# The later images' loads held until half of the votes has landed, the vote-check loads held until z's scale is known, and four small reorderings on TensorE

## The diff under test

Five edits. (1) SyncE waits for the third of the six vote parts before it issues `w_rho`, images 4 to 7 and all that follows. (2) The piece loads that waited for the Hough products of group 1 wait for `zaff`, the scale and shift of z's batch norm. (3) The third term of image 3's convolution over rho stands behind the spread of group 1. (4) The nine steps of `conv_y` are dealt out anew: 1 before the first aggregation, 2 and 3 behind the two aggregations and 3 behind the back projection (before: 2, then 1, then 1 and 3, then 2). (5) In the second layer, one of the four bias matmuls stands where one matmul that only keeps the clock up stood.

```diff
-WARM_START, WARM_SPREAD, WARM_V, WARM_NORM, WARM_L1 = 4, 2, 3, 6, (1, 2)
+WARM_START, WARM_SPREAD, WARM_V, WARM_NORM, WARM_L1 = 4, 2, 3, 6, 2
-Y_FIRST, Y_STATS, Y_LAST, Y_BACK = 2, (1, 1), 3, 2
+Y_FIRST, Y_STATS, Y_BACK = 1, (2, 3), 3
...
                     sp.dma_start(half_of(raw, c, half), ins["votec"][:, a:b]).then_inc(sem(f"votes_in{c}_{half}"), 16)
+            sp.wait_ge(sem("votes_in1_0"), 16)
             sp.dma_start(w_rho[:, :, :], ins["w_rho"]).then_inc(sem("w_rho_in"), 16)
             for b in range(J, B):
                 sp.dma_start(X[:, b, :], ins["x"][b]).then_inc(sem(f"x_in{b}"), 16)
...
             load_piece(first)
-            sp.wait_ge(sem("hough_ps"), G * NCH)
+            sp.wait_ge(sem("zaff"), 1)
             for i in range(first + 1, first + 1 + VOTE_SLOTS):
                 load_piece(i)
-            sp.wait_ge(sem("ht_norm"), G * NCH)
             load_piece(first + 1 + VOTE_SLOTS)
...
-            rho_conv(3)
+            rho_conv(3, terms=((0, 0), (1, 0)))
             spread(1)
+            rho_conv(3, terms=((0, 1),))
...
                 conv_y(Y_STATS[n])
-            conv_y(Y_LAST)
...
-                for k in range(4):
+                def bias(k):
                     nc.tensor.matmul(bank[(5 + k) % 8][:, 0:NP2], diag_b[:, k, :], ones[:, 0:1].to_broadcast([128, NP2]),
                                      start=True, stop=False)
+                for k in BAND_ORDER[:3]:
+                    bias(k)
                 pe.wait_ge(sem("pooled"), due("pooled", 1, run))
                 nc.tensor.matmul(bank[2][0:8, 256:258], w1t[:, :], pool2[:, :], start=True, stop=True).then_inc(sem("hid_ps"), 1)
-                keep_clock(WARM_L1[0], ...)
+                bias(BAND_ORDER[3])
...
-                keep_clock(WARM_L1[1], ...)
+                keep_clock(WARM_L1, ...)
```

More of the change, by code:

```diff
@@ L166 @@
 NLOOK = NCH + len(ACT_LOOKS) + len(DVE_LOOKS)
-Y_FIRST, Y_STATS, Y_LAST, Y_BACK = 2, (1, 1), 3, 2
-assert Y_FIRST + sum(Y_STATS) + Y_LAST + Y_BACK == 9
+Y_FIRST, Y_STATS, Y_BACK = 1, (2, 3), 3
+assert Y_FIRST + sum(Y_STATS) + Y_BACK == 9
 TAIL = {"h2_ps": 1, "h2_act": 2, "h2_dve": 2, "yy_ps": 4, "v_sb": 8, "vshift": 1, "vsq": 8, "vvar_ok": 1,
@@ L824, in tail @@
                 gate_part(1, 1).then_inc(sem("gate_ps"), 1)
-                for k in range(4):
+                def bias(k):
                     nc.tensor.matmul(bank[(5 + k) % 8][:, 0:NP2], diag_b[:, k, :], ones[:, 0:1].to_broadcast([128, NP2]),
                                      start=True, stop=False)
+                for k in BAND_ORDER[:3]:
+                    bias(k)
                 pe.wait_ge(sem("pooled"), due("pooled", 1, run))
                 nc.tensor.matmul(bank[2][0:8, 256:258], w1t[:, :], pool2[:, :], start=True, stop=True).then_inc(sem("hid_ps"), 1)
-                keep_clock(WARM_L1[0], bank[3][:, :], rT[:, 0, 0, 0, :], rT[:, 0, 0:2, :, :].rearrange("p k g m -> p (k g m)"))
+                bias(BAND_ORDER[3])
                 pe.wait_ge(sem("hid_sb"), due("hid_sb", 2, run))
@@ L836, in tail @@
                 mm.then_inc(sem("chm_ps"), 1)
-                keep_clock(WARM_L1[1], bank[3][:, :], rT[:, 0, 0, 0, :], rT[:, 0, 0:2, :, :].rearrange("p k g m -> p (k g m)"))
+                keep_clock(WARM_L1, bank[3][:, :], rT[:, 0, 0, 0, :], rT[:, 0, 0:2, :, :].rearrange("p k g m -> p (k g m)"))
                 pe.wait_ge(sem("chout"), due("chout", 1, run))
```

## What the kernel has to compute

```python
# layer 0, x is (8, 128, 32, 32)
y   = conv1x1(x, W_to, b_to)                                # 128 -> 32 channels
ht  = einsum('bcp,pq->bcq', relu(y), vote) / max(vote.sum(0), 1)   # Hough votes, q = rho x theta
z   = conv over rho (9 taps) of ht, + b_filt
z   = relu(batchnorm(z))                                    # statistics over all images
iht = einsum('bcq,pq->bcp', relu(z), vote) / 32             # back projection
h2  = conv3x3(concat[y, iht]) + b_cat
v   = batchnorm(x + conv1x1(h2, W_from, b_from))
# layer 1, on v: Haar transform, 1x1 fusion, batch norm, relu; a 7x7 spatial gate;
# a channel gate (w1, relu, w2, sigmoid on mean and max); 1x1 projection to four bands,
# relu, inverse Haar transform, + v
```

## Baseline

| what | value |
|---|---|
| time, median of 3 runs | 117.19 us (116.76 to 119.57) |
| profiled execution, its own time | 118.08 us |
| its span, slowest core (core 7) | 116.3 us |
| spans of the other seven cores | 113.8 to 114.5 us |
| TensorE busy | 99.1 us, 85% of the span |
| VectorE, ScalarE, GpSimd busy | 66.5, 51.4, 21.9 us |
| chain that ended last | TensorE 63%, DMA 9%, issue 8%, ScalarE 7%, VectorE 6% |
| moved by DMA | 20.90 MB, mean 180 GB/s |
| DMA rate in the 2.9 us slices from 5.8 to 58 us | 286 to 371 GB/s |
| first parts of the chain | images and votes landing until 15.92 us, then TensorE nearly without a gap |

### Profiler output for the unedited kernel

One profiled execution on the slowest core, in us unless ns is written; L12 is line 12 of the kernel. 1 busy time (PEld: TensorE's weight loads), 2 busy tenths in 40 slices (PEclk: granted clock), 3 DMA queues, 4 the chain that ended last, 5 costly groups with the idle time before them and its releaser, 6 DMA issues.

```text
span 116.3 us, 2659 instructions; the slowest of 8 cores (113.8 to 116.3 us)
## 1 busy us (share of the span) xinstructions
PE 99.1 (85%) x1098; PEld 68.1 (59%) x1098; DVE 66.5 (57%) x152; ACT 51.4 (44%) x95; POOL 21.9 (19%) x54
## 2 busy tenths in 40 slices
PE   6869869998999989997499999999976889799800
PEld 4312348968499959833159999567622338687400
DVE  0006559978849636545899120794049997543780
ACT  0041185914471024592995010990044998832200
POOL 7600000003200000199000870001005910000000
PEclk9999999999999999999999999999999999999995
DMA  1999999999999999999950894000000000000005
GB/s 21 205 305 286 287 325 288 371 317 299 337 333 305 328 333 341 330 334 323 334 228 17 297 296 137 0 6 6 0 6 0 0 0 0 0 0 0 6 8 184
DMA packets 6655, 20.90 MB, mean 180 GB/s; under 512 B 1128, under 2 KB 1520, under 8 KB 6384
## 3 DMA queue, kind: packets, MB, share of 16 engines
q1 hardware_dynamic: 6064, 17.45, 46.6%
q0 software_dynamic: 432, 3.12, 8.3%
q10 hardware_dynamic: 144, 0.13, 0.3%
HBM read 20.17 MB, written 0.52 MB: 178 GB/s over the span
## 4 chain that ended last, share of the span: by engine, by line
PE 63%; DMA 9%; issue 8%; ACT 7%; DVE 6%; SPq 3%; DVEq 1%
PE psum L638 17%; PE psum L720 11%; PE psum L626 11%; DMA raw<-votec 9%; PE psum L580 9%; ACT devs L1028 3%; PE psum L795 2%; PE psum L558 2%; PE psum L591 2%; PE psum L549 2%; PE psum L827 1%; PE psum L840 1%; PE psum L603 1%; DVE X L1303 1%; SPq L416 1%
## 5 line engine op out<-in xcount | busy, mean ns | idle before, releaser
L626 PE MATMUL psum<-ht,w_rho_r 128*128 128x360 f32 (+1 forms) x72 | 13.3, 336 | 1.0 <-ACT ht L904 1.0
L626 PEld LDWEIGHTS psum<-ht,w_rho_r 128*128 128x128 f32 x72 | 11.9, 188 | 3.2 <-ACT ht L904 2.3
L720 PE MATMUL psum<-tiles,zT 128*128 128x288 f32 (+9 forms) x84 | 13.0, 314 | 0.0
L720 PEld LDWEIGHTS psum<-tiles,zT 128*128 128x128 f32 x84 | 12.0, 189 | 1.5 <-issue 0.8
L638 PE MATMUL psum<-pad,w 32*32 32x512 f32 x288 | 11.3, 598 | 1.5 <-issue 1.5
L580 PE MATMUL psum<-ring,rT 128*128 128x160 f32 (+7 forms) x96 | 11.9, 278 | 0.3 <-ACT rT L904 0.3
L580 PEld LDWEIGHTS psum<-ring,rT 128*128 128x128 f32 x96 | 11.1, 192 | 0.6 <-ACT rT L904 0.5
L1028 ACT ACTIVATE devs<-X,small 128x1024 f32<-128x1024 f32 x8 | 9.2, 1153 | 2.3 <-DVE small L1308 2.3
L1303 DVE SCALAR_TENSOR_TENSOR X<-psum,vec,X 128x1024 f32<-128x1024 f32 x8 | 9.8, 1279 | 0.6 <-PE psum L770 0.6
L638 PE MATMUL psum<-pad_i,w 32*32 32x512 f32 x288 | 10.1, 596 | 0.0
L549 PE MATMUL psum<-X,wto 128*32 128x512 f32 x32 | 8.4, 597 | 1.6 <-DMA X<-x 1.6
(11 more groups left out here) (171 smaller groups left out, 153.5 us busy)
## 6 DMA issues: line engine op xcount, KB each, us to landing
X<-x SPq DMA_DIRECT2D x7, 512.0 KB, 14.3
early_piece<-rest SPq DMA_DIRECT2D x4, 512.0 KB, 13.7
piece_raw<-rest SPq DMA_DIRECT2D x4, 512.0 KB, 10.1
piece_votes<-rest SPq DMA_DIRECT2D x4, 512.0 KB, 14.6
piece_z<-rest SPq DMA_DIRECT2D x3, 512.0 KB, 5.6
tiles<-votet POOLq DMA_DIRECT2D x1, 1084.0 KB, 13.6
tiles<-votet POOLq DMA_DIRECT2D x1, 1082.0 KB, 16.2
tiles<-votet POOLq DMA_DIRECT2D x1, 880.0 KB, 9.4
```

What stands on the lines that cost most here:

```text
L626: mm = nc.tensor.matmul(o[:, :, c0:c0 + CSEG + pads], w_rho_r[:, wl, s, :], ht4[:, hl, b, :, CZ - CSEG - pads:CZ], start=(first and s == 0 ...
L720: return nc.tensor.matmul(bank[NR * g + r][:, :].rearrange("p (y x) -> p y x", x=WW)[:, y0:y1, x0:x1], zT[:, g, c, l, w, :, :].rearrange(" ...
```

## Expected

Bound until 15.92 us by the landing of images and votes, then by TensorE, busy almost without a gap. Terms 0.6 + 0.4 + 0.6 + 0.7 + 0.3 = 2.6 us gave 114.6; forecast 115.0 us, range 112.9 to 117.3.

## Measured

The edit saved 1.1% of the run time.

| | before | after |
|---|---|---|
| time, median of 10 runs each | 117.08 us | 115.73 us |
| ratio, with its 95% interval | | 0.9891 (0.9854 to 0.9928) |
| profiled execution, its own time | 118.08 us | 115.67 us |
| its span, slowest core | 116.3 us | 113.9 us |
| spans of the other cores | 113.8 to 114.5 us | 112.5 to 113.7 us |

The kernel is 1.1% faster, 1.35 us between the medians, where 2.2 us were forecast.

A forecast was written before the change was run, and what follows sets the result against it.

The forecast's parts named there:

- The spread: Behind the spread, three matmuls fill the 0.51 us in which TensorE waited for ScalarE's first copy: 0.4 us gained.
- The wait of 0.69 us ahead of the second aggregation: Statistics: first aggregation one step of 32 matmuls earlier, two steps of work meet its answer, so the wait goes: 0.6 us.
- The votes: At the opening, holding back images 4 to 7 leaves the votes more of the DMA engines: 0.6 us at the second part.
- The price of the vote hold: Image 7, ahead of group 1's projection, lands about 0.5 us later within 1.9 us of slack: no loss counted.
- The held piece loads: At 55.77 us TensorE stood 1.46 us on nothing shown; quieter DMA may take this away, half counted: 0.7 us.
- the wait that swallowed part of the sum: Some of the summed gain will be swallowed by the next wait: 115.0 us said instead of 114.6.
- The step put behind the back projection only moves: The step moved from ahead of the back projection to behind it only moves; no gain counted in the sum.
- The tail: Fourth bias matmul leaves the 1.74 us stretch of eight passes and replaces a warming matmul: at most 0.4 us, 0.3 counted.
- The strongest way to the other side: Held images over 3 us late delay group 1's projection; loads from 54 us stall back projection: about 119.8 us; over 2% slower 0.06.

## Looking back

### Why the direction was right, and which steps missed

The measured outcome, 1.35 us off the slowest core, has two causes that overlap: TensorE's new order, and the held piece loads. Up to the last products a core got 1.66 us faster in the mean, 1.54 of it from the first spread of rows on. In that part the new order alone takes off 1.04 us, the two holds on the loads alone take off 1.04 us, and both together 1.54 and not 2.08. Alone the order ran in 116.24 us and the holds in 116.21, with 117.3 for the kernel before beside them.

The order gains at two places, at the same size with and without the holds: the work moved behind the spread of the second group takes 0.48 us off every core, and the earlier first aggregation of z's statistics 0.63 us. The held piece loads gain at a third place, the row of `conv_y` matmuls between the second aggregation and the back projection. There TensorE stops behind the 49th matmul and waits for nothing that the profile shows. A transfer of 16 KB of instructions starts at about that time, and TensorE goes on 2.2 to 2.7 us behind its start. The later this transfer starts against TensorE's work, the longer the stretch: with three steps of `conv_y` in the row it grows by 0.96 us per us in 28 cores, and is the same within 0.02 us in the 12 cores where the transfer starts 1.1 us or more ahead of the row. So the stop is read as TensorE waiting for its next block of code. Without the piece hold the changed kernel took 116.17 us, and without the vote hold, beside it, 115.69: what the holds give comes from the pieces.

Step by step:

- The spread, forecast 0.4 us: measured 0.48. Right.
- The wait of 0.69 us ahead of the second aggregation, forecast 0.6: measured 0.63. Right.
- The votes, forecast 0.6 us from holding back the images' loads: measured 0.12, inside the scatter between cores. With the hold on images and `w_rho` alone taken out of the changed kernel it took 115.69 us, no more than with it. The second vote part, which opens the work, lands 9.59 us from its issue with the hold and 9.80 before. This term missed: the prediction named the reason itself (queues worked mostly in order) and put down 0.6 us all the same. Loads that are issued later on the same queue took almost nothing from those ahead. The Trainium skill, "DMA: Bandwidth & Descriptors", section "Queues, rings and completion order", says that on each DMA engine the descriptors of a ring are consumed in ring order; by that rule the hold has little to give, and the trace agrees, with 0.21 us between the two.
- The price of the vote hold, forecast nil with image 7 landing 0.5 us later: GpSimd, which waits for image 7, issued its first tiles at 28.16 us in the mean of the cores, 27.58 before, and TensorE did not wait ahead of the second group's projection. Right.
- The held piece loads, forecast 0.7 us as half of a stop of 1.46 us that one core showed: this did help, but what it was worth depends on the rest. With the two holds alone the stretch from the second aggregation to the back projection fell from 5.70 to 4.66 us in the mean of the cores. On top of the new order the holds took 0.49 us off it (4.78 to 4.29), and counted against the kernel before only 0.35 us are left, since the order by itself had made it 0.14 us longer. The reason lies in when the code comes. The order brings TensorE to this place 1.11 us earlier, while the transfer, counted from the first spread, starts only 0.8 us earlier without the holds (28.32 to 27.52 us) and 0.3 us earlier with them (27.36 to 27.05). This is the wait that swallowed part of the sum.
- "The step put behind the back projection only moves": with that step put back ahead, the two stretches were 31.17 us instead of 30.96. Right within 0.2 us. With three steps TensorE has to wait 0.35 to 0.43 us for the first transposed chunk of z where the code is in time; where it is late, the stop covers that wait.
- The tail, forecast 0.3: measured 0.07. Ahead of the hidden layer's products 0.27 us were gained. But the bias matmul that took the place of a warming matmul is longer (0.70 us against 0.50 in the same place on core 0), so the next products started 0.76 instead of 0.56 us behind the hidden layer's, and 0.20 were lost again.

The forecast of 115.0 us thus had three terms too large (0.48 us on the votes, 0.35 on the stop, 0.23 in the tail), together 1.06 of 2.6 us, and had taken off 0.4 for a wait that it did not name. That it came within 0.8 us of the measured time owes something to this allowance. The strongest way to the other side, images over 3 us late, was far off: 0.6 us.

The Trainium skill, "Runtime: NRT & Kernel Launch", section "Instruction fetch mechanics", says that instruction memory is refilled in 16 KiB blocks, fetched while the current one runs, and that the cost of crossing a boundary is "mostly hidden". The trace agrees on the size (packets of 16,384 bytes). It differs on the cost: up to 1.46 us on one core, and 0.95 us in the mean between two kernels that differ only in the matmuls at the very start, four of 384 columns or eight of 192 (4.78 and 3.83 us in this stretch).

What stays open is what triggers the transfer. Eight matmul and eight weight load records more at the start moved it 1.8 us, far more than the 0.27 us that eight matmuls of the row take (1.06 us for 32). So perhaps the request had stood behind a wait of TensorE for the statistics and now stands ahead of it. This was not tried. The second aggregation starts 0.31 us ahead of the row in every core, and with the holds alone, where TensorE's program is as before, the transfer starts ahead of it in all eight cores. So a request held by that wait does not fit; the first aggregation, 2.45 to 2.90 us ahead of the row, comes before the transfer in all 64 cores. Full DMA engines do not by themselves make the transfer late: in the kernel with the eight small matmuls they are full and it is early. But the loads count too: the piece hold added to the reorderings moved the start from 0.26 to -0.80 in the mean, added to reorderings and vote hold from 0.13 to -0.21, and both holds alone from -0.05 to -1.01. Why is not shown.

### What to carry to other kernels

A stop of TensorE on "issue" behind the same instruction in every core, whatever the order of the work ahead, was a late block of code here. Look for the 16 KB transfer on the instruction queue and at how long ahead of the stop it starts, before more work is gained ahead of that place, since part of it is handed back there (1.04 and 1.04 us gave 1.54). Two edits that each shorten the way to one late arrival, or bring that arrival forward, must not be summed. Holding loads back for those issued ahead of them on the same queue gave these next to nothing (0.12 us).

### What the runs showed that was not expected

Four warming matmuls of 384 columns made eight of 192, in idle time at the very start, took 0.95 us out of a stretch 45 us later (4.78 to 3.83 us, and all eight cores within 0.01 us of each other, where they had been 3.95 to 5.56). With them the reorderings, without any hold on the loads, took 2.00 us off a core from the first spread on, more than the 1.54 of the whole change; this is one execution (115.98 us, with 117.94 for the kernel before beside it). And holding back the loads, with TensorE's program as it was, was worth 1.04 us in a stretch in which the trace shows TensorE waiting for no data.
